# The first attention taken in groups of four samples, with their tails sharing 32-row and 32-column tiles of TensorE

**Trace summary.** One profiled execution on the slowest core, in us unless ns is written; L12 is line 12 of the kernel. 1 busy time (PEld: TensorE's weight loads), 2 busy tenths in 40 slices (PEclk: granted clock), 3 DMA queues, 4 the chain that ended last, 5 costly groups with the idle time before them and its releaser, 6 DMA issues.

```text
span 876.9 us, 18625 instructions
## 1 busy us (share of the span) xinstructions
PE 703.5 (80%) x5467; PEld 601.6 (69%) x5467; DVE 583.2 (67%) x1562; ACT 471.4 (54%) x1280; POOL 359.0 (41%) x593
## 2 busy tenths in 40 slices
PE   3888999999999957999989888755669768778720
PEld 2447998588899724888877776545669667667610
DVE  4946776689755495488898777664747556566524
ACT  5446555856656547677776665224336445444410
POOL 0220110078533242222254694797420545455551
PEclk9979999989999979699999999868779999999965
DMA  8100000023000399940000000001133656665537
GB/s 228 25 28 1 0 0 1 0 69 90 31 1 0 109 340 352 339 126 2 2 3 8 31 27 14 26 25 46 33 107 123 218 177 216 213 210 201 181 113 257
DMA packets 63418, 87.02 MB, mean 99 GB/s; under 512 B 8609, under 2 KB 48318, under 8 KB 63103
## 3 DMA queue, kind: packets, MB, share of 16 engines
q1 hardware_dynamic: 53791, 73.39, 25.7%
q0 software_dynamic: 5344, 10.80, 3.7%
q10 hardware_dynamic: 4224, 2.10, 0.8%
HBM read 24.70 MB, written 37.19 MB: 71 GB/s over the span
## 4 chain that ended last, share of the span: by engine, by line
PE 49%; DVE 17%; issue 13%; ACT 10%; another core or an unknown queue 3%; POOL 3%; DMA 2%; DVEq 1%; SPq 1%; POOLq 0%; ACTq 0%
PE ps3a L1121 3%; PE ps3a L1119 2%; PE ps L1051 2%; PE ps3b L1091 2%; DVE h_f L1889 2%; PE ps L986 2%; PE ps3a L986 2%; PE ps3b L996 2%; PE ps3a L1120 2%; PE ps3a L996 2%; DVE hT L668 2%; PE ps3a L1078 2%; DVE arena L1773 2%; PE ps3b L915 1%
## 5 line engine op out<-in xcount | busy, mean ns | idle before, releaser
L818 POOL DMA_INDIRECT rows_by_token<-yrow,homei x93 | 91.5, 984 | 113.2 <-DVE yrow L1907 89.8
L1375 ACT CAST h_hi<-h_f 128x384 fp32r<-128x384 f32 x86 | 44.1, 513 | 92.0 <-DVE h_f L1889 66.9
L700 POOL TENSOR_TENSOR mg_low<-tvc,mg_high 128x256 fp32r<-128x256 f32 x64 | 46.2, 743 | 40.7 <-DVE mg_high L1520 40.7
L1324 ACT ACTIVATE arena<-ps3a,arena 128x141 f32<-128x141 f32 x192 | 55.9, 389 | 11.7 <-DVE arena L1773 10.0
L1912 DVE TENSOR_TENSOR h_lo<-h_f,h_hi 128x384 fp32r<-128x384 f32 x86 | 48.1, 559 | 17.6 <-ACT h_hi L1375 8.8
L1889 DVE TENSOR_TENSOR h_f<-ps,h_s 128x384 f32<-128x384 f32 x43 | 23.9, 557 | 49.6 <-PE ps3a L1121 22.1
L1749 DVE RECIPROCAL arena<-ps 128x141 f32<-128x141 f32 x32 | 33.3, 1041 | 29.6 <-PE ps L1054 18.6
L1773 DVE TENSOR_REDUCE arena<-ps3a 128x2 f32<-128x282 f32 x96 | 38.7, 442 | 10.8 <-PE ps3a L1078 9.6
L1306 ACT ACTIVATE arena<-ps,vec,cst 128x141 f32<-128x141 f32 x32 | 15.1, 471 | 55.7 <-PE ps L1069 41.5
L1119 PE MATMUL ps<-x_hi,wb 128*128 128x384 f32 x62 | 23.4, 377 | 24.1 <-DVE x_lo L1874 20.6
L693 POOL COPY arena<-xn 128x141 f32 (+1 forms) x32 | 9.9, 310 | 78.0 <-PE ps3b L931 61.9
(11 more groups left out here) (422 smaller groups left out, 2666.0 us busy)
## 6 DMA issues: line engine op xcount, KB each, us to landing
rows_by_expert<-zeros SPq DMA_DIRECT2D x1, 18915.0 KB, 61.1
wb<-wparts SPq DMA_DIRECT2D x31, 512.0 KB
wb<-wparts SPq DMA_DIRECT2D x31, 256.0 KB
xrow<-rows_by_expert SPq DMA_DIRECT2D x31, 195.0 KB
rows_by_token<-zeros SPq DMA_DIRECT2D x2, 2304.0 KB, 44.3
tvc<-in_L_ffn_tv_W_dram SPq DMA_DIRECT2D x32, 128.0 KB
ysum<-rows_by_token SPq DMA_DIRECT2D x10, 320.0 KB, 6.2
arena<-in_x_dram SPq DMA_DIRECT2D x2, 1024.0 KB, 7.2
```

The source lines that it names most:

```text
L700: pool.tensor_tensor(mg_low[:, s, :], tvc[:, r, s * 256:(s + 1) * 256], mg_high[:, s, :].bitcast(F32), ALU.subtract).then_inc(S("mg_low"), 1)
L818: pool.indirect_dma_start(yt[:, :], bass.IndirectOffsetOnAxis(ap=homei[:, q, s:s + 1], axis=0), yrow[:, q, s, :], None, oob_is_err=True).t ...
L1324: ins = act.activation(b_e[:, q, h, :], bank[2 + i][:, (h % 2) * N:(h % 2) * N + N], ACT.Exp, bias=b_nm[:, q, h:h + 1])
L1375: act.copy(h_hi[:, s, 0:n], h_f[:, s, 0:n]).then_inc(S("h_hi"), 1)
```

**Old kernel.**

| what | us |
|---|---|
| median of three runs | 888.86 |
| the profiled execution, its own time | 878.77 |
| its span | 876.9 |
| TensorE busy in it | 703.5 |
| VectorE busy | 583.2 |
| ScalarE busy | 471.4 |
| GpSimd busy | 359.0 |

**Computes.**

```python
q, k, v = (qkv[:, :, 0], qkv[:, :, 1], qkv[:, :, 2])
attn = jax.nn.softmax(jnp.einsum('bnd,bmd->bnm', q, k) * SCALE, axis=-1)
o = jnp.einsum('bnm,bmd->bnd', attn, v)
o = jnp.einsum('bnd,ed->bne', o, w_proj) + b_proj
return v + o
```

**Patch.** Four samples form a group; there are eight groups. The 128 kept queries of each sample are handled as before. Of the tails:

- scores: the four samples' 13 tail queries (padded to 32) use four 32-column tiles and land in four 32-partition strips of one bank region, so one exp and one scaling serve the four samples;
- transposes: one for each sample's kept queries and keys, and three per group (tail queries with kept keys, kept queries with tail keys, tail queries with tail keys), seven per group in place of sixteen;
- values: a matmul per sample, straight from `xn`, and one per group for the four tails;
- result: per sample the `v0` matmul and the kept keys' part; the tail keys' part runs in four 32-row tiles, as four matmuls of 128 columns (kept queries) and four of 13 columns (tail queries).

Copies, maxima and additions on ScalarE and VectorE take three samples or one, or all four, at a time. Queries and results share banks 2 to 5, so TensorE's result for group u waits until ScalarE has copied the queries of group u + 3, and its queries for group u until VectorE has added the results of group u - 4. The loops are written out instead of run by hardware loops, with a lag of three groups. GpSimd's memsets get smaller (one over all of `a_e` goes), its 32 copies of a sample become eight of four tails. ln1 centres into banks 6, 7, 0, 1. The diff, without the lines removed (the functions that they were in are printed above):

```diff
+Q = 4
+NQ = B // Q
+NW = P + 32
...
+        a_u = take(2 * Q * NW).rearrange("p (k j n) -> p k j n", k=2, j=Q)
+        a_xt = take(2 * P).rearrange("p (k j n) -> p k j n", k=2, j=Q)
+        a_v = take(2 * Q * P).rearrange("p (k j n) -> p k j n", k=2, j=Q)
+        a_e = take(2 * (Q + 1) * NW).rearrange("p (k j n) -> p k j n", k=2, j=Q + 1)
+        a_tt = take(2 * P).rearrange("p (k j n) -> p k j n", k=2, j=Q)
+        a_tk = take(2 * P).rearrange("p (k j n) -> p k j n", k=2, j=Q)
+        a_t = take(2 * Q * N).rearrange("p (k j n) -> p k j n", k=2, j=Q)
+        a_tv = take(2 * 3 * P).rearrange("p (k m n) -> p k m n", k=2, m=3)
+        a_m = take(2 * 3 * (Q + 1)).rearrange("p (k m) -> p k m", k=2)
...
+        def centred(name, t):
+
+            return bank[(6, 7, 0, 1)[t % 4] if name == "ln1" else t % 4][:, 0:CH]
...
-                        pe.wait_ge(S("a_u_ready"), B)
-                        pe.wait_ge(S("a_h"), -(-CH // N))
+                        pe.wait_ge(S("a_e_ready"), (Q + 1) * NQ)
+                        pe.wait_ge(S("a_h"), 2)
                     if name == "ln2" and t == 1:
-                        pe.wait_ge(S("a_e_ready"), B)
-                        pe.wait_ge(S("a_t_ready"), B)
-                        pe.wait_ge(S("a_h"), B)
+                        pe.wait_ge(S("a_h"), 2 * NQ)
                     if follows:
                         pe.wait_ge(S("lnf_added"), t + 1)
-                    pe.matmul(bank[r][:, 0:CH], C("centre"), chunk(src, t), start=True, stop=True).then_inc(S("ln_cen"), 1)
+                    pe.matmul(centred(name, t), C("centre"), chunk(src, t), start=True, stop=True).then_inc(S("ln_cen"), 1)
...
+            for u in range(NQ):
+                if u >= 2:
+                    pool.wait_ge(S("a_tt_done"), u - 1)
+                pool.tensor_copy(a_xt[:, u % 2, :, 0:NTAIL], by_sample(xn)[:, Q * u:Q * u + Q, P:N]).then_inc(S("a_x_ready"), 1)
...
+            def attn0_scores(u):
+                q = u % 2
+                pe.wait_ge(S("a_u_ready"), u + 1)
+                if u == 0:
+                    normed(pe, "ln1", NCH)
+                for j in range(Q):
+                    if u and j == 0:
+                        pe.wait_ge(S("a_e_ready"), (Q + 1) * (u - 1) + 2)
+                    if u and j == 2:
+                        pe.wait_ge(S("a_e_ready"), (Q + 1) * u)
+                    mm = pe.matmul(bank[j // 2][:, j % 2 * N:j % 2 * N + N], a_u[:, q, j, 0:P], sample(xn, Q * u + j), start=True, stop=True, skip_group_check=True)
+                    if j == 1:
+                        mm.then_inc(S("a_s_done"), 1)
+                for j in range(Q):
+                    mm = pe.matmul(bank[1][32 * j:32 * j + 32, 2 * N:3 * N], a_u[:, q, j, P:NW], sample(xn, Q * u + j), start=True, stop=True, skip_group_check=True)
+                mm.then_inc(S("a_s_done"), 1)
+
+            def attn0_values(u):
+                if u:
+                    pe.wait_ge(S("a_t_ready"), u)
+                for j in range(Q):
+                    at = (Q * u + j) * N
+                    mm = pe.matmul(bank[6][:, j * P:(j + 1) * P], xn[:, at:at + P], pq[:, 1, :], start=True, stop=True, skip_group_check=True)
+                mm.then_inc(S("a_v_done"), 1)
+
+            def attn0_queries(u):
+                if u < 4:
+                    normed(pe, "ln1", min(NCH, -(-Q * (u + 1) * N // CH)))
+                if u >= 4:
+                    pe.wait_ge(S("a_h"), 2 * (u - 3))
+                for j in range(Q):
+                    if u == 0 and j == 2:
+                        pe.wait_ge(S("ln_var_read"), NCH)
+                    mm = pe.matmul(bank[2 + j][:, 0:N], pq[:, 0, :], sample(xn, Q * u + j), start=True, stop=True)
+                    if j >= 2:
+                        mm.then_inc(S("a_u_done"), 1)
+
+            def attn0_turn(u):
+                q = u % 2
+                pe.wait_ge(S("a_v_ready"), u + 1)
+                pe.wait_ge(S("a_a_ready"), 4 * u + 1)
+                for j in range(Q):
+                    mm = pe.transpose(bank[6][:, j * P:(j + 1) * P], a_e[:, q, j, 0:P], ident)
+                mm.then_inc(S("a_t_done"), 1)
+                pe.wait_ge(S("a_a_ready"), 4 * u + 4)
+                pe.wait_ge(S("a_x_ready"), u + 1)
+                if u:
+                    pe.wait_ge(S("a_tt_ready"), 2 * u)
+                pe.transpose(bank[7][:, 0:P], a_e[:, q, Q, 0:P], ident)
+                pe.transpose(bank[7][:, P:2 * P], a_tk[:, q], ident)
+                pe.transpose(bank[7][:, 2 * P:3 * P], a_tt[:, q], ident)
+                pe.matmul(bank[7][:, 3 * P:], a_xt[:, q], pq[:, 1, :], start=True, stop=True, skip_group_check=True).then_inc(S("a_tt_done"), 1)
+
+            def attn0_result(u):
+                q = u % 2
+                pe.wait_ge(S("a_t_ready"), u + 1)
+                pe.wait_ge(S("a_tt_ready"), 2 * u + 2)
+                if u + 3 < NQ:
+                    pe.wait_ge(S("a_u_ready"), u + 4)
+                else:
+                    pe.wait_ge(S("a_h"), 2 * u)
+                for j in range(Q):
+                    o = bank[2 + j][:, 0:N]
+                    pe.matmul(o, W("v0"), sample(xn, Q * u + j), start=True, stop=False, skip_group_check=True)
+                    pe.matmul(o, a_v[:, q, j, :], a_t[:, q, j, :], start=False, stop=False, skip_group_check=True)
+                for j in range(Q):
+                    rows = slice(32 * j, 32 * j + 32)
+                    pe.matmul(bank[2 + j][:, 0:P], a_tv[rows, q, 2, :], a_tv[rows, q, 0, :], start=False, stop=False, skip_group_check=True)
+                for j in range(Q):
+                    rows = slice(32 * j, 32 * j + 32)
+                    mm = pe.matmul(bank[2 + j][:, P:N], a_tv[rows, q, 2, :], a_tv[rows, q, 1, 32 * j:32 * j + NTAIL], start=False, stop=True, skip_group_check=True)
+                mm.then_inc(S("a_o_done"), 1)
+            for t in range(NQ + 3):
+                if 0 <= t - 1 < NQ:
+                    attn0_scores(t - 1)
+                if 0 <= t - 2 < NQ:
+                    attn0_values(t - 2)
+                if t < NQ:
+                    attn0_queries(t)
+                if 0 <= t - 2 < NQ:
+                    attn0_turn(t - 2)
+                if t >= 3:
+                    attn0_result(t - 3)
...
+            def attn0_values(u):
+                act.wait_ge(S("a_v_done"), u + 1)
+                if u >= 2:
+                    act.wait_ge(S("a_o_done"), u - 1)
+                act.copy(a_v[:, u % 2].rearrange("p j n -> p (j n)"), bank[6]).then_inc(S("a_v_ready"), 1)
+
+            def attn0_queries(u):
+                if u >= 2:
+                    act.wait_ge(S("a_s_done"), 2 * (u - 1))
+                act.wait_ge(S("a_u_done"), 2 * u + 1)
+                act.copy(a_u[:, u % 2, 0:3, 0:N], ps3a[:, :, 0:N])
+                act.wait_ge(S("a_u_done"), 2 * u + 2)
+                act.copy(a_u[:, u % 2, 3, 0:N], bank[5][:, 0:N]).then_inc(S("a_u_ready"), 1)
+
+            def attn0_exps(u):
+                q = u % 2
+                if u >= 2:
+                    act.wait_ge(S("a_t_done"), u - 1)
+                    act.wait_ge(S("a_tt_done"), u - 1)
+                for j in range(Q + 1):
+                    if j in (0, 2):
+                        act.wait_ge(S("a_m_ready"), 2 * u + 1 + j // 2)
+                    at = (j - j // 2 * 2 if j < Q else 2) * N
+                    act.activation(a_e[:, q, j, 0:N], bank[0 if j < 2 else 1][:, at:at + N], ACT.Exp, bias=a_m[:, q, j:j + 1],
+                                   accum_out=a_m[:, q, Q + 1 + j:Q + 2 + j]).then_inc(S("a_e_ready"), 1)
+            for t in range(NQ + 2):
+                if t >= 2:
+                    attn0_values(t - 2)
+                if t < NQ:
+                    attn0_queries(t)
+                if 0 <= t - 1 < NQ:
+                    attn0_exps(t - 1)
...
+            def attn0_results(u):
+                dve.wait_ge(S("a_o_done"), u + 1)
+                for bnk, at, n in ((ps3a[:, :, 0:N], Q * u, 3), (ps3b[:, 0:1, 0:N], Q * u + 3, 1)):
+                    dve.scalar_tensor_tensor(by_sample(hT)[:, at:at + n, :], bnk, V("b_proj"), by_sample(hT)[:, at:at + n, :], ALU.add, ALU.add).then_inc(S("a_h"), 1)
+
+            def attn0_maxima(u, half):
+                dve.wait_ge(S("a_s_done"), 2 * u + 1 + half)
+                if u >= 2:
+                    dve.wait_ge(S("a_e_ready"), (Q + 1) * (u - 1))
+                n = 2 + half
+                dve.tensor_reduce(a_m[:, u % 2, 2 * half:2 * half + n], bank[half][:, 0:n * N].rearrange("p (a n) -> p a n", a=n),
+                                  AX, ALU.max, negate=True).then_inc(S("a_m_ready"), 1)
+
+            def attn0_turned(u):
+                q = u % 2
+                dve.wait_ge(S("a_t_done"), u + 1)
+                if u >= 2:
+                    dve.wait_ge(S("a_o_done"), u - 1)
+                dve.tensor_copy(a_t[:, q, :, 0:P], bank[6].rearrange("p (j n) -> p j n", j=Q)).then_inc(S("a_t_ready"), 1)
```

(58 more changed lines are left out.)

41 lines of the change are left out of this document (2 added, 39 removed).

**Outcome.** Run time went down by 1.3%.

The kernel after takes 874.59 us (median of four runs, 872.28 to 878.07) against 889.12 before (four runs, 888.16 to 889.52): a ratio of 0.9865, with a 95% interval of 0.9833 to 0.9897. It was forecast at 875.5. The profiled execution took 873.42 us, with a span of 871.6; for it the prediction had 865.4.

What follows compares the result with a forecast made beforehand. TensorE was taken to bound the attention stage: eight groups 55.9 us plus filling and draining 9.4 make 65.3 against 78.7, 13.4 less, so 888.86 becomes 875.5 us; range 871.5 to 882.

Steps and rivals of the forecast that it cites:

- The bound: In the attention stage TensorE, busy 60.00 of 60 us, sets the time, and still does after the change.
- The step: TensorE's time per group of four samples in the attention: 6.99 us where four samples took 9.32.
- turning: TensorE's seven transposes at 0.11 us and one matmul of 0.22 per group: 0.99 us.
- The result's tails: Per group, four 32-row matmuls of 128 columns with tiling changes, 0.54 us, and four of 13 columns, 0.28.
- the 13 columns: Four small result matmuls per group on 32-row tiles: 0.28 us, between 0.12 and 0.48.
- the tail scores: Four 32-column-tile matmuls per group: 0.255 us, with 0.09 for each change of tiling, 0.435 with both.
- Filling and draining: TensorE's waits at the attention pipeline's start and end: 9.4 us where they were 4.1, so +5.3 us.
- The ring: Attention's loop of queries, copies, exps, scaling, additions: about 6.5 us, 0.5 to spare; as slower pace-setter, 7.8, kernel 882 (6%).
- Shifts earlier as it is: All behind the attention stage moves earlier unchanged, so the profiled execution comes to 865.4 us.
- something outside the account: Any move behind ln2 by more than a microsecond or two would be unexplained by the prediction.
- Tiles that don't overlap: Rival: attention's small matmuls do not run side by side; group 8.4 us, stage 76.2, kernel 886.4 (4%).
- The fall of the clock: Rival: TensorE's clock drops while the attention pipeline fills, adding 3 us, kernel 878.5 (12%); slower than before, 3%.

Runs made afterwards that it cites:

- ring_1: Kernel after plus one extra VectorE product of 512 columns per group, behind the scaling; the step stayed at 7.07 us.
- no_tiles: Kernel after with full-array matmuls in place of the tiles; step 8.49 us, stage 76.95 us, ratio to before 1.002.
- tail_first: Kernel after with tail scores moved ahead of the full scores; step 6.87 us, stage 66.6 us, ratio to before 0.9852.
- trimmed: tail_first with group 0's exps before group 1's query copies and the last group's result in other banks; stage 63.1 us, ratio to before 0.9831.
- ring_4: Kernel after plus four extra VectorE products of 512 columns per group, behind the scaling; step 8.42 us.

**Why the prediction was right.**

**The bound.** Right: TensorE, by the window above, by ring_1 (0.62 us more VectorE work per group costs nothing) and by no_tiles (the step grows by 1.42 us with TensorE's longer matmuls).

**The step.** 6.99 us forecast, 7.07 measured, from errors that mostly cancel. Queries (0.97), turning (0.99) and the result's full part (1.92) came out as summed. The result's tails with the way in and out were put at 0.82 and took 0.65 (103.11 to 103.76): I had the 13 columns at 0.28, and they cost 0.13. Against that, the scores took 1.17 in place of 0.966 + 0.09, the tail scores 0.37 in place of 0.345, and the values 1.00 in place of 0.88. What the last three have in common is one term that was missing: behind a change of tiling the first full matmuls take about 0.11 longer, beyond the gap of 0.09. The earlier trace rows had a hint: L1081 and L1053, the first full matmuls behind tiles, have 0.49 and 0.51, where one of 141 columns has 0.40 or 0.41 elsewhere. I priced the gap and not what follows it. Much the same stands behind plain waits (0.51 at 70.99 after 0.50 us of idle time, 0.48 at 131.57 after 1.15), so it isn't the tiling's alone. tail_first, with one return less, gives back 0.20 per group: twice what I read from the gaps. The Trainium skill (TensorEngine Tiling (Array Packing), Key Properties) says that changing the tiling mode drains the engine. The trace agrees, with some 0.2 us per return; that it is a drain is not shown here.

**Filling and draining.** 9.4 us forecast; 65.44 - 8 x 7.07 = 8.9 measured. The waits that I named are those of the trace, in the same places; the first, 1.68 us, comes in two parts, 0.50 ahead of the last two of the first queries and 0.59 ahead of the first scores. trimmed shows for the 1.15 us of the draining that they are on the path, but for 0.13.

**The ring.** Right in what it is, by ring_4; its slack was under-sized, 0.5 against 1.2 us. The trace of after shows why: from the start of the queries to the first exp it takes 1.56 us and not 1.77 and a handover, since the copy of three samples starts while the last query matmul is on its way, and the handovers are 0.03 to 0.06 us. That VectorE could be half as slow again did not go with a slack of 0.5: scaling and additions are 2.4 us of the ring, and half of that is 1.2.

**What lies behind.** "Shifts earlier as it is" held up to the experts, and not behind them: the profiled execution was forecast at 865.4 and took 873.42 us, and of the 13.2 us only 3.6 were left at the last routed record. That is the sign of something outside the account that the prediction named, and what it is stays open. That the medians agree within 1 us of the forecast is partly luck: three measurements of this kernel gave ratios of 0.9865, 0.9879 and 0.9846, around the 0.985 that the stage's 13.2 us make.

**The rivals.** Tiles that don't overlap: the case didn't happen. Its price came near (76.2 us forecast for the stage, 76.95 measured in no_tiles), but partly by luck: it had 0.4 for the matmuls of 13 columns, which took 0.81, and some 0.4 for changes of tiling, of which no_tiles has none. The fall of the clock did not happen in the kernel after, in any of three profiles, but in tail_first it did in two of two, behind a wait 1.1 us longer; there it cost 1.6 us, not 3. It was the nearest danger, and the 12% were not too many.

**What to carry to other kernels.**

Small matmuls that use a quarter of the rows or columns are worth gathering until four of them fill the array side by side; here the same matmuls on the full array left 1.7 of the 13.2 us. Lay tiled work of both kinds next to each other, since each return to the full array costs about 0.2 us. A coarser software pipeline pays for its larger unit in filling and draining (4.1 us before, 8.9 after), so shorten those waits, and look at TensorE's clock when one of them grows.

**What was not expected of the hardware.**

- A 13-column fp32 matmul costs 0.2 us on the full array, but four on 32 rows cost 0.13 together behind tiles of the same kind.
- The first full matmuls behind tiles take about 0.11 us longer though their engine shows no idle time (values 1.00 in the kernel after, 0.89 in tail_first).
- The granted clock fell to 0.50 behind a wait of 2.44 us, in both profiles of tail_first, and not behind waits of 1.36 (nine profiles) and 1.62 (one).
- The routed stage of the experts took 163.8 to 176.9 us with the same instructions, about as much apart as the change is worth, at granted clocks of 0.95 and 0.90.
